# Layer two's diagonal blocks inverted by outer products, and one slot comparison for eight columns in the sorts

### Which function is being tuned?

```python
beta = jax.nn.sigmoid(x @ Wbeta.T + bbeta) * 2.0
w = w / (jnp.linalg.norm(w, axis=-1, keepdims=True) + 1e-06)
def step(S, inp):
    q_t, k_t, v_t, w_t, beta_t, g_t = inp
    Sw = jnp.einsum('bhdm,bhm->bhd', S, w_t)
    S = S - beta_t[:, :, None, None] * jnp.einsum('bhd,bhm->bhdm', Sw, w_t)
    S = S + jnp.einsum('bhd,bhm->bhdm', k_t, v_t)
    res = jnp.einsum('bhgd,bhdm->bhgm', q_t.reshape(B, HKV, G, D) * scale, S)
    ...
```

```python
oh = jax.nn.one_hot(a, N, dtype=jnp.int32)
rank = jnp.cumsum(oh, axis=0) - oh
pos = jnp.take_along_axis(rank, a[:, None], axis=1)[:, 0]
dest = jnp.where(keep, a * C + pos, N * C)
buf = jnp.zeros((N * C, D), x.dtype).at[dest].set(x_flat[token], mode='drop')
```

### What was edited?

In the first stage the two operands of the diagonal products are exchanged, so that the blocks come out transposed. The load back is cut into eight, one for each two sequences; load i is issued behind store i + 1, and the last one at the start of the inverting stage. The tile for it moves into a space around both stages. The inversion takes, for each i, an outer product of column i of the inverse so far with a row of the loaded block, and adds it to all later columns; a multiply and an add over a rectangle of i + 1 by 31 - i elements in each block take the place of the multiply and the reduce. In the sorts, the comparison with the slots is one operation over eight columns, with f16 operands; the comparison with the tiles reads its scalars from the tile of all columns, a copy of eight columns per turn falls away, and the turns are written out instead of looped. grouped_sort_block is changed in the same way as sort_block. Each load has a semaphore of its own for the store that it waits for.

```diff
@@ -878,26 +878,25 @@
                     chain.done(nc.vector.tensor_tensor(dest_f[:], dest_f[:], keep[:], ALU.mult))
                     chain.done(nc.vector.tensor_copy(route.dest[:], dest_f[:]))
 
-                nc.vector.tensor_copy(columns[:, 0], lo[:].rearrange("t b k -> t (b k)"))
+                chain.done(nc.vector.tensor_copy(columns[:, 0], lo[:].rearrange("t b k -> t (b k)")))
                 nc.vector.tensor_copy(columns[:, 1], hi[:].rearrange("t b k -> t (b k)"))
                 chain.done(nc.vector.scalar_tensor_tensor(out=columns[:, 2].rearrange("t (b k) -> t b k", k=P), in0=lo[:],
                                                           scalar=float(-(NTOK // SLOTS)), in1=per_row(token[:], P),
                                                           op0=ALU.mult, op1=ALU.add))
-                v.sem_inc(hots_used, 2)
-
-                def turn(i, p):
-                    v.wait_ge(hots_used, i + 1)
-                    nc.vector.tensor_copy(cur[:, p], columns[:, :, bass.ds(i * R, R)]).then_inc(cur_ready, 1)
-                    v.wait_ge(cur_ready, i + 1)
+                chain.done(nc.vector.tensor_copy(low_h[:], columns[:, 0]))
+                for i in range(B * P // R):
+                    p = i % 2
+                    if i >= 2:
+                        v.wait_ge(hots_used, i - 1)
+                    nc.vector.tensor_tensor(low_hot[:, p], per_tile(iota_h[:, 0:SLOTS], R),
+                                            per_row(low_h[:, R * i:R * i + R], SLOTS), ALU.is_equal)
                     for r in range(R):
-                        nc.vector.tensor_scalar(low_hot[:, p, r], iota_h[:, 0:SLOTS], cur[:, p, 0, r:r + 1], None,
-                                                ALU.is_equal)
-                        last = nc.vector.tensor_scalar(high_tok[:, p, r], iota_h[:, 0:NT], cur[:, p, 1, r:r + 1],
-                                                       cur[:, p, 2, r:r + 1], ALU.is_equal, ALU.mult)
+                        n = R * i + r
+                        last = nc.vector.tensor_scalar(high_tok[:, p, r], iota_h[:, 0:NT], columns[:, 1, n:n + 1],
+                                                       columns[:, 2, n:n + 1], ALU.is_equal, ALU.mult)
                         if r % (R // 2) == R // 2 - 1:
                             last.then_inc(hots, 1)
 
-                turns(v, B * P // R, turn)
                 v.wait_ge(who_ps, 1)
                 nc.vector.tensor_scalar(route.who[:], p_who[:, 0:NT], idle[:], None, ALU.add)
 
...
@@ -922,15 +921,14 @@
                     pe.wait_ge(passed_ready, 1)
                     nc.tensor.matmul(p_col[0:1, 0:NT], K.ones[0:E, 0:1], passed[:], start=True, stop=True).then_inc(te_ps, 1)
                 nc.tensor.matmul(p_who[:, 0:NT], zeros_h[:], iota_h[:, 0:NT], start=True, stop=False)
-                def turn(i, p):
+                for i in range(B * P // R):
                     for r in range(R):
                         if r % (R // 2) == 0:
                             pe.wait_ge(hots, 2 * i + r // (R // 2) + 1)
-                        last = nc.tensor.matmul(p_who[:, 0:NT], low_hot[:, p, r], high_tok[:, p, r], start=False,
+                        last = nc.tensor.matmul(p_who[:, 0:NT], low_hot[:, i % 2, r], high_tok[:, i % 2, r], start=False,
                                                 stop=False)
                     last.then_inc(hots_used, 1)
 
-                turns(pe, B * P // R, turn)
                 nc.tensor.matmul(p_who[:, 0:NT], zeros_h[:], iota_h[:, 0:NT], start=False, stop=True).then_inc(who_ps, 1)
 
 
...
@@ -1263,8 +1261,19 @@
 
             layer_norm_block(nc, "a1_ln", K.h, xn, beside=first_loads, stats=K.stats)
             householder_projections(nc, K, xn, wkv, wwq, wbg, bbg, loads, kv, wq, bg, ss)
-        diagonal_products(nc, K, wq, bg, ss, wt, diag_dram)
-        invert_and_attend_ahead(nc, K, kv, wq, wt, diag_dram, inv_dram)
+        with Space(nc) as s2:
+            low = s2.sb("a1_low", [T, T // CK, CK, CK])
+            low_in = s2.sem("a1_low_in")
+            stored = [s2.sem(f"a1_diag_stored{i}") for i in range(B // 2)]
+
+            def load_back(sp, i):
+                pairs = slice(2 * NH * i, 2 * NH * i + 2 * NH)
+                sp.wait_ge(stored[i], 16)
+                sp.dma_start(low[pairs].rearrange("p n j i -> p (n j) i"), diag_dram[:, pairs].rearrange("t p c -> p t c")
+                             ).then_inc(low_in, 16)
+
+            diagonal_products(nc, K, wq, bg, ss, wt, diag_dram, stored, load_back)
+            invert_and_attend_ahead(nc, K, kv, wq, wt, low, low_in, load_back, inv_dram)
         solve_and_attend(nc, K, wo, kv, wq, wt, inv_dram)
     end_of_layer(nc)
 
...
@@ -1436,7 +1445,7 @@
                         for g in range(2):
                             for j in range(PER):
                                 r = slice(DH * j, DH * j + DH)
-                                last = nc.tensor.matmul(pd[t, j, g], wt[r, b, 2 + g, t], wt[r, b, g, t], start=True,
+                                last = nc.tensor.matmul(pd[t, j, g], wt[r, b, g, t], wt[r, b, 2 + g, t], start=True,
                                                         stop=True)
                     last.then_inc(d_ps, 1)
 
@@ -1452,11 +1461,12 @@
                 for i in range(B // 2):
                     sp.wait_ge(neg_ready, 2 * i + 2)
                     sp.dma_start(diag_dram[:, 2 * NH * i:2 * NH * i + 2 * NH],
-                                 neg[:, 2 * i:2 * i + 2].rearrange("t u h c -> t (u h) c")).then_inc(stored, 16)
-                sp.wait_ge(stored, 16 * (B // 2))
-
-
-def invert_and_attend_ahead(nc, K, kv, wq, wt, diag_dram, inv_dram):
+                                 neg[:, 2 * i:2 * i + 2].rearrange("t u h c -> t (u h) c")).then_inc(stored[i], 16)
+                    if i:
+                        load_back(sp, i - 1)
+
+
+def invert_and_attend_ahead(nc, K, kv, wq, wt, low, low_in, load_back, inv_dram):
 
 
 
...
@@ -1467,9 +1477,7 @@
     NH, DH, PER, CK = 8, 32, 4, 32
     F = NH * DH
     NC = T // CK
-    HALF = CK // 2
     with Space(nc) as s:
-        low = s.sb("a1i_low", [T, NC, CK, CK])
         inv = s.sb("a1i_inv", [T, NC, CK, CK])
         terms = s.sb("a1i_terms", [T, NC, CK, CK])
         kvt = s.sb("a1i_kvt", [T, 2, 4, T])
@@ -1478,23 +1486,14 @@
         p_s = s.ps("a1i_p_s", [T, PER, 512])
         p_t = [s.ps(f"a1i_p_t{u}", [T, 4, T]) for u in range(2)]
         p_r = [s.ps(f"a1i_p_r{u}", [T, 2, F]) for u in range(2)]
-        low_in, inv_made, own, stored, done, t_ps, t_ready, s_ps, copied, b_ready, a_ready, r_ps, r_done = (
-            s.sem("a1i_" + n) for n in ("low_in", "inv_made", "own", "stored", "done", "t_ps", "t_ready", "s_ps", "copied",
+        inv_made, own, stored, done, t_ps, t_ready, s_ps, copied, b_ready, a_ready, r_ps, r_done = (
+            s.sem("a1i_" + n) for n in ("inv_made", "own", "stored", "done", "t_ps", "t_ready", "s_ps", "copied",
                                         "b_ready", "a_ready", "r_ps", "r_done"))
-
-        def sums(i, first, last):
-
-            shape = [T, NC, last - first, i - first]
-            return (nc.vector.tensor_tensor(out=terms[:, :, first:last, first:i], in0=inv[:, :, first:last, first:i],
-                                            in1=low[:, :, i, first:i].unsqueeze(2).to_broadcast(shape), op=ALU.mult),
-                    lambda: nc.vector.tensor_reduce(out=inv[:, :, first:last, i], in_=terms[:, :, first:last, first:i],
-                                                    axis=AX.X, op=ALU.add))
 
         with nc.Block() as block:
             @block.sync
             def _(sp):
-                sp.dma_start(low[:].rearrange("p n i j -> p (n i) j"), diag_dram.rearrange("t p c -> p t c")
-                             ).then_inc(low_in, 16)
+                load_back(sp, B // 2 - 1)
                 sp.wait_ge(done, 1)
                 sp.dma_start(inv_dram, inv[:].rearrange("p n k i -> p (n k) i")).then_inc(stored, 16)
                 sp.wait_ge(stored, 16)
@@ -1521,14 +1520,14 @@
             @block.vector
             def _(v):
                 v.wait_ge(inv_made, NC)
-                v.wait_ge(low_in, 16)
+                v.wait_ge(low_in, 16 * (B // 2))
                 chain = Own(v, own)
-                for i in range(1, CK):
-                    parts = [sums(i, first, min(i, first + HALF)) for first in range(0, i, HALF)]
-                    chain.done(parts[-1][0])
-                    for _, reduced in parts:
-                        last = reduced()
-                    chain.done(last)
+                for i in range(CK - 1):
+                    shape = [T, NC, i + 1, CK - 1 - i]
+                    later = (slice(None), slice(None), slice(0, i + 1), slice(i + 1, CK))
+                    chain.done(nc.vector.tensor_tensor(out=terms[later], in0=inv[:, :, 0:i + 1, i].unsqueeze(3).to_broadcast(shape),
```

(18 more changed lines are left out.)

### Where does the old version spend its time?

The page is one execution under the profiler, slowest core; times in us unless marked ns, Lnnn a source line. Parts: engine busy times, 40 slices in busy tenths (PEclk is TensorE's granted clock), DMA queues, the critical chain, the costliest instruction groups (busy, mean ns, idle before and its releaser), DMA issues. The chain is left out here.

```text
span 1560.4 us, 29532 instructions
## 1 busy us (share of the span) xinstructions
PE 860.4 (55%) x9380; PEld 655.5 (42%) x9381; DVE 847.1 (54%) x3001; ACT 481.8 (31%) x1518; POOL 564.0 (36%) x632
## 2 busy tenths in 40 slices
PE   0299573918688068832914326166413899995221
PEld 0166463904577056521603215065302577773110
DVE  3766525435469724546443653556598577764232
ACT  1222331603266045420301103111200688883000
POOL 4233203232265111102753014400010777774774
PEclk9999785959799559955855556578555999997555
DMA  6000000110120131042412102480060445442112
GB/s 183 0 0 0 0 28 24 51 51 1 57 57 4 55 76 26 15 124 81 107 48 51 50 27 75 139 276 0 29 121 3 110 130 134 133 128 73 52 52 61
DMA packets 135352, 102.73 MB, mean 66 GB/s; under 512 B 34624, under 2 KB 121536, under 8 KB 134976
## 3 DMA queue, kind: packets, MB, share of 16 engines
q1 hardware_dynamic: 119104, 68.19, 15.7%
q0 software_dynamic: 16128, 32.99, 8.3%
HBM read 72.82 MB, written 26.21 MB: 63 GB/s over the span
## 5 line engine op out<-in xcount | busy, mean ns | idle before, releaser
L1110 POOL DMA_INDIRECT L_ffn_c_og<-L_ffn_o_dram,L_ffn_dest x160 | 154.7, 967 | 112.5 <-PEq L1101 48.6
L2732 POOL DMA_INDIRECT L_ffn_x_xg<-L_ffn_xn_dram,L_ffn_who x160 | 153.1, 957 | 99.7 <-POOLq L2564 51.2
L2755 PE MATMUL L_ffn_x_p_h<-L_ffn_wgu,L_ffn_x_xgt 128*128 x320 | 100.9, 439 | 0.0
L2859 DVE SCALAR_TENSOR_TENSOR L_ffn_x_hid<-L_ffn_x_sg,L_ffn_x_gate,L_ffn_x_p_h 128x128 f32<-128x128 f32 x160 | 55.6, 347 | 53.8 <-ACT L_ffn_x_sg L2812 52.5
L1141 DVE TENSOR_TENSOR h<-h,L_ffn_c_og 128x128 f32 x96 | 28.1, 293 | 83.4 <-DMA L_ffn_c_og<-L_ffn_o_dram,L_ffn_dest 83.3
L997 POOL DMA_INDIRECT L_ffn_x_xg<-L_ffn_xn_dram,L_ffn_who x48 | 46.3, 964 | 59.2 <-POOLq L993 36.8
L2807 ACT ACTIVATE L_ffn_x_xgt<-L_ffn_x_p_t 128x128 f32<-128x128 f32 x160 | 32.0, 292 | 94.5 <-PE L_ffn_x_p_t L2748 94.4
L2755 PEld LDWEIGHTS L_ffn_x_p_h<-L_ffn_wgu,L_ffn_x_xgt 128*128 128x128 f32 x320 | 55.1, 192 | 13.1 <-issue 0.4
L1488 DVE TENSOR_TENSOR a1i_terms<-a1i_inv,a1i_low 128x4 f32<-128x4 f32 (+30 forms) x46 | 50.4, 1121 | 15.8 <-DMA a1i_low<-a_diag_dram 14.8
L2812 ACT ACTIVATE L_ffn_x_sg<-L_ffn_x_p_h 128x160 f32<-128x160 f32 x160 | 48.3, 304 | 27.6 <-PE L_ffn_x_p_h L2755 26.3
L1979 POOL DMA_INDIRECT L_ffn_x_xg<-L_ffn_xn_dram,L_ffn_who x40 | 37.9, 948 | 44.5 <-POOLq L1977 32.6
(11 more groups left out here) (536 smaller groups left out, 2634.1 us busy)
## 6 DMA issues: line engine op xcount, KB each, us to landing
L_ffn_o_dram<-L_ffn_x_ob SPq DMA_DIRECT2D x104, 128.0 KB, 1.8
L_ffn_wgu<-in_L_ffn_Wg SPq DMA_DIRECT2D x1, 5120.0 KB, 17.1
L_ffn_wgu<-in_L_ffn_Wu SPq DMA_DIRECT2D x1, 5120.0 KB, 32.5
L_ffn_xn_dram<-L_ffn_xn SPq DMA_DIRECT2D x4, 1024.0 KB, 6.2
L_ffn_wd<-in_L_ffn_Wd SPq DMA_DIRECT2D x4, 1024.0 KB, 13.5
L_ffn_x_xg<-L_ffn_xn_dram,L_ffn_who POOLq DMA_INDIRECT x248, 2.6
L_ffn_w2a<-in_L_ffn_W SPq DMA_DIRECT2D x5, 512.0 KB, 9.9
L_ffn_c_og<-L_ffn_o_dram,L_ffn_dest POOLq DMA_INDIRECT x160, 2.5
```

The costliest lines, as they stand in the source:

```text
L1110: g.indirect_dma_start(out=og[:, u, r, :], out_offset=None, in_=o_dram, in_offset=bass.IndirectOffsetOnAxis(ap=dest_c[:, n:n + 1], axis=0) ...
L2732: g.indirect_dma_start(out=xg[:, t % DEEP, u, :], out_offset=None, in_=xn_dram, in_offset=bass.IndirectOffsetOnAxis(ap=route.who[:, U * t ...
L2755: nc.tensor.matmul(p_h[u][:, 0:2 * H], xgt[:, t % 2, u, :], wgu[:, expert(pe, experts, t, u)].rearrange("c e n -> c (e n)"), start=True, s ...
L2859: nc.vector.scalar_tensor_tensor(out=hid[:, u], in0=sg[:, u, 0:T], scalar=gate[:, t % 2, u:u + 1], in1=p_h[u][:, H:H + T], op0=ALU.mult, o ...
```

### How fast was the old version?

| what | value |
|---|---|
| median of three runs | 1566.39 us |
| lowest and highest | 1564.38 and 1567.99 us |
| profiled execution, its own time | 1562.07 us |
| profiled execution, span | 1560.4 us |
| TensorE busy | 860.4 us (55%) |
| VectorE busy | 847.1 us (54%) |
| GpSimd busy | 564.0 us (36%) |
| ScalarE busy | 481.8 us (31%) |

### Did it help?

Run time went down by 1.5%.

The kernel after the change takes 1542.37 us (median of four runs, 1539.78 to 1545.69), against 1565.74 us for the kernel before: a ratio of 0.9845, with a 95% interval of 0.9812 to 0.9878. That is 23 us less; 36 were forecast, and the time lies just above the range.

What follows compares the result with a forecast made beforehand. The prediction took VectorE's serial chain of multiplies and reduces to bound the inverting stage. It summed 1566.4 - 31 (inversion) - 5 (sorts) = 1530 us, with a range of 1518 to 1541 us.

Steps and rivals of the forecast that it cites:

- The price of the chain: Inverting stage, VectorE: the new multiplies and adds, at the old multiply's 1.48 ns an element, take 67 us with gaps.
- The start of the inversion: Inverting stage: with loads pair by pair, VectorE starts near 433 us instead of 441.6, its start set by the identity fill.
- The identity fill: GpSimd, before the inversion: takes 4.92 us, comes about 1.3 us earlier, and sets when VectorE starts.
- The floor of the other engines: Inverting stage: the inversion ends near 501 us, level with the other engines at 502 to 505; 31 us booked.
- The sorts: Each turn of eight columns loses 1.5 us and gains 1.2; 3.6 us over 12 turns, about 5 with the small sorts.
- The small sorts: Three small sorts: their eight turns raise the sorts' saving from 3.6 us to about 5 us.
- The way to a slower kernel that was named: Inversion: strided, broadcast operands cost twice 1.48 ns an element; chain 129 us, kernel about 1590 us; chance of slower 0.02.

Runs made afterwards that it cites:

- the trace of 37.0 us: The changed kernel with GpSimd's 32 masks in the inverting stage acting on one element each, eight loads kept; one execution took 1533.8 us.

### Why was the prediction wrong: right direction, two terms mis-sized?

The forecast was 1530 us, and 1542.4 us were measured. The change was worth 23 us, not 36. Faster was right; but the inversion, which was to bring 31 us, brought 10.8, and the sorts, which were to bring 5, brought about 9. The main cause of the smaller gain is that all 62 operations of the new inversion on VectorE read two tensors from SBUF, and GpSimd's masks beside them hold such an operation up. (A mask is an affine_select over 1,024 elements of the attention's products; there are two for each of the 16 sequences, 32 in all, in the stage of the inversion.) The chain of the 62 operations takes 81.4 us as it is, and 57.6 us in a kernel whose masks touch one element each. The forecast had 67.

**The price of the chain (forecast 67 us, measured 81.4).** That the masks cost the multiply something was seen rightly; the size was wrong. The forecast took the old multiply's mean of 1.48 ns an element, against 1.21 for the reduce, as the price beside the masks, and rounded up. That puts (1.48 - 1.21) x 43,648 elements = 11.8 us on the masks, by the element. The mean mixed two prices. The timeline of the kernel before shows them (VectorE and GpSimd; L1512 is a mask):

```profile
456.81 1.10 DVE L1488 TENSOR_TENSOR a1i_terms<-a1i_inv,a1i_low 128x900 f32<-128x900 f32 x1
457.94 1.09 DVE L1490 TENSOR_REDUCE a1i_inv<-a1i_terms 128x60 f32<-128x900 f32 x1
457.96 1.09 POOL L1512 TENSOR_SCALAR_AFFINE_SELECT a1i_bm<-a1i_bm 128x1024 f32<-128x1024 f32 x1 [1.24 <-ACT a1i_bm L1548]
459.01 1.09 POOL L1512 TENSOR_SCALAR_AFFINE_SELECT a1i_am<-a1i_am 128x1024 f32<-128x1024 f32 x1
459.07 2.11 DVE L1488 TENSOR_TENSOR a1i_terms<-a1i_inv,a1i_low 128x1024 f32<-128x1024 f32 x1
461.21 1.22 DVE L1490 TENSOR_REDUCE a1i_inv<-a1i_terms 128x64 f32<-128x1024 f32 x1
```

Over 900 elements the multiply without a mask and the reduce, with one input, beside a whole mask take the same, 1.10 and 1.09 us. Over 1,024 elements the reduce takes 1.22 us, and the multiply, with two inputs, beside a mask 2.11. The surcharge does not grow with the size: after the change, an operation over 924 elements took 1.12 us once the masks had ended (504.7 us) and 1.89 us beside them; one over 540 elements took 0.72 and 1.63. So a mask that meets such an operation costs VectorE 0.77 to 0.91 us once. The old chain spent nearly half its time in reduces and ran on for 34 us behind the last mask, and its multiplies carried only 50.4 - 41.1 = 9.3 us of surcharge. The new chain offers the masks nothing but operations of two inputs: it is busy for 79.2 us with the masks and 55.7 us without, and so pays 23.5 us, 0.73 us for each of the 32 masks (one of them had ended before the chain began). GpSimd pays as well: in the timeline after (VectorE and GpSimd), the operations and the masks take turns.

```profile
466.47 1.89 DVE L1530 TENSOR_TENSOR a1i_inv<-a1i_inv,a1i_terms 128x924 f32<-128x924 f32 x1
467.93 1.39 POOL L1511 TENSOR_SCALAR_AFFINE_SELECT a1i_bm<-a1i_bm 128x1024 f32<-128x1024 f32 x1 [0.54 <-ACT a1i_bm L1547]
468.39 1.93 DVE L1528 TENSOR_TENSOR a1i_terms<-a1i_inv,a_low 128x960 f32<-128x960 f32 x1
469.27 2.00 POOL L1511 TENSOR_SCALAR_AFFINE_SELECT a1i_am<-a1i_am 128x1024 f32<-128x1024 f32 x1
470.35 1.93 DVE L1530 TENSOR_TENSOR a1i_inv<-a1i_inv,a1i_terms 128x960 f32<-128x960 f32 x1
```

The second mask of a sequence takes 2.00 us here, 1.09 where nothing is in its way. The Trainium skill, page "SBUF — State Buffer", section "Who interferes with whom", states this: a VectorE instruction with two SBUF inputs contends with a GpSimd instruction that reads SBUF, the one that came second waits, and the reduce never contends. These traces agree: beside a mask the reduce over 900 elements takes 1.09 us, nothing more than without, and the operations with two inputs over 1,024 elements take 2.0 to 2.1 us instead of 1.22.

**The start of the inversion (forecast near 433 us, measured 441.1).** The step read: "The loads pair by pair leave only the last small one behind the last store". The stage ahead multiplies the diagonal blocks on TensorE and negates them on VectorE; counted from its first negation, the inversion was to start after 39 us. It started after 48.9 us, 47.6 before the change. Of these 9.9 us too many, 3.6 lie behind the last negation and 6.3 ahead of it. Behind it the inversion followed after 15.2 us before the change, was to follow after 6.6, and followed after 10.2. The identity fill was not the last thing waited for: it was done at 438.4 us, and the last two loads, issued at 431.7 and 434.2 us, were waited for until 441.1. Nor did the fill come 1.3 us earlier, since the block no longer waits for the stores: it started 2.6 us behind the last negation, 2.8 before. Cut into eight, the load makes 16,512 packets of about 128 bytes instead of 4,112 of about 512, so that the last load is not one eighth of 12.3 us, but landed 6.9 us behind its issue. Ahead of the last negation, these packets ran beside the diagonal products, which became 6.3 us longer; the forecast had put this at nothing. The waits of that stage before the change, and then after it (who waited for what, in all, times, longest):

```profile
DVE a1d_neg L1397 <- PE a1d_p_d L1439: 18.7, 16, 2.8
...
PE a1d_p_d L1439 <- issue: 6.4, 7, 1.7
```

```profile
DVE a1d_neg L1406 <- PE a1d_p_d L1448: 25.0, 16, 3.3
...
PE a1d_p_d L1448 <- issue: 10.6, 8, 2.8
```

TensorE stood still in the middle of its products for 4.2 us more, waiting for nothing that the profile shows, and VectorE waited 6.3 us more for it. That the loads cause this is shown by six traces: in the two that have the eight loads inside the stage it took 38.7 and 37.0 us, in the four that have none there 32.3 to 33.3, two of these with the operands exchanged (one load behind the stage: 32.6; eight loads behind it: 33.3). The granted clock (1.00 is 2.4 GHz, 0.50 is 1.2 GHz) had a lower mean too, 0.58 against 0.72 over the stage; but it does not explain the length, for with eight loads behind the stage it was 0.65 from the first negation to the last store, with them inside it 0.64 in the trace of 37.0 us. By what way packets in the DMA queues hold up TensorE's issue is not shown. The profile lists a queue of instruction transfers on the same DMA engines; from its packets and its share, one such transfer took an estimated 1.2 us in this stage before the change (8 of them, 1.6% of 16 engines over 37 us) and 1.5 us after it (9, 2.2%, 39 us), so that late instructions are one possible way. On the whole no worth of the eight loads can be measured: with one load the kernel took 1543.9 us, with eight 1542.4, and the intervals of the ratios overlap almost wholly. The Trainium skill, page "DMA: Bandwidth & Descriptors", section "Specifications", puts the smallest transfer at full rate at 512 bytes; the 86 GB/s of the 128-byte packets, when the eight loads ran together behind the stage, against 163 GB/s of the one load agree with it.

**The floor of the other engines (forecast 502 to 505 us).** The masks and TensorE's work beside the inversion ended near 504 us, as forecast, but the chain ran on for 19 us behind the last mask, so this floor never mattered.

**The sorts (forecast 5 us, measured 9).** The new sorts alone took 9.1 us from the kernel. The comparison over 1,024 elements was priced at 1.2 us and took 1.22; f16 made it no faster than an f32 operation of that size (1.22 without a mask). In the last sort a turn lost 0.38 us, not 0.30, because the next operation starts 1.14 us behind the start of the new comparison (1150.55 and 1151.69 us) and not 1.2; the comparisons with the tiles cost 0.23 us each before and after: 12 turns, 4.6 us instead of 3.6. The small sorts were mis-sized most. They got 1.4 us for eight turns in the sum. A turn of the first sort went from 3.08 us (a copy at 247.98 us, the next at 251.06) to 2.71 us (a comparison at 247.49, the next at 250.20), and VectorE's wait of 1.2 us in all at the entry of the three old loops is gone. From the copy of their columns to the finished list, the three took 29.0 us before and 25.5 after, 3.5 us less. So the traces show 8 us for all sorts, within the interval of 5.6 to 12.5 us of the 9.1 measured.

**The sum.** The distance from the first negation to the store of the inverses fell from 141.2 to 130.4 us: 10.8 us, where 31 were booked. The chain's price had 14.4 us too little and its start 9.9; as the forecast let the inversion end at 504 us, with the other engines, though its own terms gave 500, the two together come to the 20 us that are missing. With the sorts' 9.1 the 10.8 make 20 us, against 23 measured with an interval of 19 to 29 us (0.9878 and 0.9812 of 1565.7). The way to a slower kernel that was named, operations at twice the multiply's price because of their operands' strides, did not come: without the masks the new operations cost 55.7 us / 43,648 elements = 1.28 ns, little more than the 1.21 of the old reduce.

### What carries over to other kernels?

Before a chain of VectorE is priced, count its operations with two SBUF inputs and the GpSimd operations that read SBUF beside them: here a mask of 1.09 us cost 0.73 us on the mean, and 0.77 to 0.91 us in single meetings over 540 to 1,024 elements, and a reduce beside such a mask was spared. A mean over a group of instructions hides such a surcharge; the forms of one size, with and without the other engine, show it. And before a transfer is cut to bring a part of it forward, look at what the cut does to the packets, and at the stage that they will run beside: over 16 partitions instead of 128 they became four times smaller; the inversion followed 5 us sooner behind the last negation, and that last negation came 6.3 us later.

### What was not expected of the hardware?

The solving stage, which reads the inverses and stands behind the inversion, has the same code in all six traces. It took from 105.6 to 115.1 us between the first and the last of its right-hand sides, and its granted clock stood mostly at 0.50 for the first 40 to 80 us before it rose for good. Windows of 20 us of that stage in the kernel before, from its start (columns: window, length, busy us and instructions of TensorE, its weight loads, VectorE, ScalarE, GpSimd; then granted clock, DMA share, GB/s):

```profile
561.90:581.90 20.00, 17.50 (x476) 13.11 (x476) 4.99 (x13) 10.60 (x36) 3.53 (x6) 0.50 0.18 29
581.90:601.90 20.00, 16.68 (x554) 12.03 (x551) 10.03 (x27) 11.42 (x38) 4.12 (x7) 1.00 0.17 27
```

And in the kernel with the new sorts alone, whose attention is the same:

```profile
580.30:600.30 20.00, 19.66 (x427) 13.49 (x421) 7.55 (x20) 8.96 (x31) 2.94 (x5) 0.50 0.11 19
600.30:620.30 20.00, 19.66 (x413) 13.65 (x405) 7.34 (x19) 8.89 (x31) 2.94 (x5) 0.50 0.12 20
620.30:640.30 20.00, 16.70 (x528) 11.85 (x528) 9.84 (x27) 11.15 (x37) 4.12 (x7) 0.99 0.15 24
```

Before the change, the clock went from 1.2 to 2.4 GHz (0.50 to 1.00) 40 us behind the start of the stage, in the kernel with the new sorts alone 80 us behind it. In both, TensorE had been idle between the last of its work beside the inversion and this stage, and then, from the second window on, 87 to 98% busy for as long as the clock stood at 0.50. The stage took 105.6 us in the first and 115.1 us in the second; with the change as a whole it took 110.8. So the 5.1 us that the two traces show as lost in this stage are within what it does without any change to it, and the trace of before happened to have its shortest form. With them the two traces would differ by 21.5 us, near the 23 of the medians. What decides the moment of the rise is not shown; it was not tried.
